# Last pass: one of five parts subtracted by TensorE in its banks and multiplied from there by VectorE

### What does this kernel compute?

```python
# x: (4, 64, 400, 400) f32
center = einsum('nchw,oc->nohw', x, w_center)
step = relu(einsum('nchw,oc->nohw', x, w_step))
prob = sigmoid(einsum('nchw,oc->nohw', x, w_prob))          # one channel
offset = transpose(center * step, (0, 2, 3, 1))
# each pixel writes its own coordinates to the pixel at its rounded offset;
# the last writer wins; x is sampled bilinearly at the coordinates so found
sampled = grid_sample_bilinear(x, grid)
proped = sampled * prob + x * (1.0 - prob)
return x * prob + proped * (1.0 - prob)
```

### What was edited?

The last of the five parts of a tile (`j = 4`) is no longer a transposition. TensorE first multiplies the matching pixels of `f` by a negated identity into the half of `ps_a` and then adds the transposed sampled rows, as ordinary products with the identity, so the half holds s - f. VectorE multiplies that part straight out of `ps_a`, and then the first four parts from SBUF. The last pass over the tile is unchanged.

```diff
+BARE = (PARTS - 1) * PART
...
+        minus = sb("minus", [P, P])
...
+                    def turn_difference(j):
+
+                        pe.wait_ge(s_df, g * PARTS + (j - 1))
+                        flat = flat_a[:, (k * PARTS + j) % 2]
+                        by_pixel = ring[:, k % XRING, :].rearrange("p (q r) -> p r q", r=RUN)
+                        for at, size in ((0, 4), (4, 1)):
+                            pe.matmul(flat[:, at * P:(at + size) * P].rearrange("p (r q) -> p r q", r=size), minus[:, :],
+                                      by_pixel[:, j * PART + at:j * PART + at + size, :], start=True, stop=False)
+                        for r in range(PART):
+                            mm = pe.matmul(flat[:, r * P:(r + 1) * P], sampled[:, j * PART + r, :], ident[:, :],
+                                           start=False, stop=r in (3, PART - 1))
+                        mm.then_inc(s_st, 1)
...
-                    for j in range(2, PARTS):
+                    for j in range(2, PARTS - 1):
                         turn(j)
+                    turn_difference(PARTS - 1)
...
-                    for j in range(PARTS):
+                    for j in range(PARTS - 1):
                         dve.wait_ge(s_st, g * PARTS + (j + 1))
...
                             ALU.subtract).then_inc(s_df, 1)
+                    dve.wait_ge(s_gq, (g + 1) * STEPS)
+                    dve.wait_ge(s_st, (g + 1) * PARTS)
+                    o_runs, z_runs = (ap.rearrange(by_run, r=RUN) for ap in (o, zbuf[:, k % 2, :]))
+                    nc.vector.scalar_tensor_tensor(
+                        o_runs[:, :, BARE:RUN], z_runs[:, :, BARE:RUN], 0.25,
+                        flat_a[:, (k * PARTS + PARTS - 1) % 2, 0:PART * P].rearrange("p (r q) -> p q r", r=PART),
+                        ALU.subtract, ALU.mult).then_inc(s_df, 1)
+                    dve.wait_ge(s_df, g * PARTS + (PARTS - 1))
+                    ins = nc.vector.scalar_tensor_tensor(o_runs[:, :, 0:BARE], z_runs[:, :, 0:BARE], 0.25,
+                                                         o_runs[:, :, 0:BARE], ALU.subtract, ALU.mult)
+                    own3.done(ins)
                     dve.wait_ge(s_df, (g + 1) * PARTS)
-                    dve.wait_ge(s_gq, (g + 1) * STEPS)
-
-                    ins = nc.vector.scalar_tensor_tensor(o, zbuf[:, k % 2, :], 0.25, o, ALU.subtract, ALU.mult)
-                    own3.done(ins)
                     dve.wait_ge(s_dve3, g + 1)
                     nc.vector.tensor_tensor(o, f, o, ALU.subtract).then_inc(s_o, 1)
...
+            prepare(ts(minus[:, :], ident[:, :], -1.0, None, ALU.mult))
```

### Where does the old version spend its time?

How to read it: one execution, slowest core, us unless ns; L and a number is a source line. 1 busy time by engine, 2 the same in 40 slices (tenths; PEclk the granted TensorE clock), 3 DMA queues, 4 the chain that set the end, 5 groups by cost and what they waited for, 6 DMA issues and landing times.

```text
span 2215.5 us, 27369 instructions
## 1 busy us (share of the span) xinstructions
PE 1778.9 (80%) x9000; PEld 1067.4 (48%) x9000; DVE 1678.6 (76%) x2564; ACT 1308.5 (59%) x1674; POOL 355.1 (16%) x307
## 2 busy tenths in 40 slices
PE   6989799878588798842788787888878888888886
PEld 3555455545355455421455455455445444445543
DVE  4443662575775762479999988899989999999998
ACT  5867666667466666522455555655565655665554
POOL 0000000030000525410555355610000000000000
PEclk9999999999799899976899999999999999999998
DMA  7999999999799999983899999999999999999996
GB/s 295 390 381 409 404 391 396 403 373 343 263 348 382 401 387 400 395 315 126 332 425 424 425 426 427 423 428 429 429 426 429 428 428 430 429 430 429 428 428 266
DMA packets 168839, 859.78 MB, mean 388 GB/s; under 512 B 40017, under 2 KB 76658, under 8 KB 117532
## 3 DMA queue, kind: packets, MB, share of 16 engines
q1 hardware_dynamic: 144636, 683.91, 77.2%
q10 hardware_dynamic: 14400, 163.85, 17.4%
q0 software_dynamic: 9696, 10.68, 1.5%
HBM read 513.07 MB, written 348.45 MB: 389 GB/s over the span
## 4 chain that ended last, share of the span: by engine, by line
DMA 32%; PE 29%; DVE 23%; issue 9%; SPq 4%; ACT 1%; DVEq 0%; ACTq 0%; POOLq 0%
DMA fbuf<-sampled_rows 18%; DMA ring<-x 11%; PE ps_a L691 6%; DVE obuf L1332 6%; PE ps_a L662 5%; PE ps_b L698 5%; DVE obuf L1324 4%; PE ps_a L642 4%; PE ps_b L632 4%; DVE first_only L1332 3%; PE ps_b L662 3%; DVE first_only L1324 2%; DMA steps<-obuf 2%; PE ps_b L642 2%; SPq L440 2%
## 5 line engine op out<-in xcount | busy, mean ns | idle before, releaser
L793 ACT ACTIVATE zbuf<-ps_b 128x800 f32<-128x800 f32 x400 | 329.3, 823 | 504.3 <-PE ps_b L698 487.8
L691 PE MATMUL ps_a<-ident,fbuf 128*128 128x128 f32 x2500 | 381.3, 295 | 281.0 <-DMA fbuf<-sampled_rows 132.5
L698 PE MATMUL ps_b<-ring,w_gt 128*128 128x400 f32 x1600 | 595.2, 518 | 4.8 <-ACT zbuf L793 4.7
L691 PEld LDWEIGHTS ps_a<-ident,fbuf 128*128 128x128 f32 x2500 | 289.5, 148 | 406.5 <-DVE obuf L1324 223.8
L698 PEld LDWEIGHTS ps_b<-ring,w_gt 128*128 128x128 f32 x1600 | 298.7, 197 | 249.7 <-ACT zbuf L793 88.7
L796 ACT ACTIVATE zbuf<-zbuf,mhalf 128x800 f32<-128x800 f32 x400 | 385.1, 963 | 13.0
L1324 DVE TENSOR_TENSOR obuf<-ps_a,ring 128x640 f32<-128x640 f32 x335 | 263.6, 820 | 41.6 <-PE ps_a L691 27.0
L771 ACT COPY fbuf<-ps_a 128x1024 f32<-128x1024 f32 x200 | 199.5, 1016 | 115.2 <-PE ps_a L662 115.1
L662 PE MATMUL ps_a<-first_only,mix 128*128 128x512 f32 x532 | 251.6, 605 | 9.9 <-ACT first_only L731 9.2
L1332 DVE SCALAR_TENSOR_TENSOR obuf<-zbuf,obuf 128x3200 f32<-128x3200 f32 x67 | 234.0, 3493 | 6.8
L1335 DVE TENSOR_TENSOR obuf<-ring,obuf 128x3200 f32<-128x3200 f32 x67 | 234.0, 3492 | 2.3
(11 more groups left out here) (193 smaller groups left out, 1673.2 us busy)
## 6 DMA issues: line engine op xcount, KB each, us to landing
ring<-x SPq DMA_DIRECT2D x200, 1600.0 KB, 17.1
fbuf<-sampled_rows SPq DMA_DIRECT2D x100, 1600.0 KB, 24.1
sampled_rows<-fbuf SPq DMA_DIRECT2D x100, 1536.0 KB
out<-obuf ACTq DMA_DIRECT2D x67, 1600.0 KB, 11.7
out<-first_only ACTq DMA_DIRECT2D x33, 1600.0 KB, 11.7
products<-first_only SPq DMA_DIRECT2D x384, 25.0 KB
first_only<-products SPq DMA_DIRECT2D x48, 200.0 KB
sampled_rows<-fbuf SPq DMA_DIRECT2D x100, 64.0 KB
```

Of the source, the lines that this page charges most:

```text
L691: mm = pe.transpose(flat[:, r * P:(r + 1) * P], sampled[:, j * PART + r, :], ident[:, :])
L698: mm = pe.matmul(ps_b[:, (j % 2) * 2 + h, 0:W], w_gt[:, :], f[:, j * HALF + h, :], start=True, stop=True)
L793: nc.scalar.activation(rows, ps_b[:, (j % 2) * 2:(j % 2) * 2 + HALF, 0:W], ACT.Sigmoid).then_inc(s_sg, 1)
```

### How long did it take before?

| | before |
|---|---|
| time, median of 3 runs | 2213.63 us |
| the profiled execution's own time | 2217.05 us |
| its span in the trace | 2215.5 us |
| TensorE busy (matmul) | 1778.9 us, 80% |
| VectorE busy | 1678.6 us, 76% |
| ScalarE busy | 1308.5 us, 59% |
| DMA, mean over the span | 388 GB/s |
| chain of waits | DMA 32%, PE 29%, DVE 23%, issue 9%, SPq 4% |

### What happened to the run time?

Change in run time: +8.1%.

| | before | after |
|---|---|---|
| time, median | 2213.63 us | 2394.9 us (5 runs, 2392.05 to 2396.86) |
| span of the profiled execution | 2215.5 us | 2390.5 us |
| TensorE busy (matmul) | 1778.9 us, 80% | 2033.4 us, 85% |
| VectorE busy | 1678.6 us, 76% | 1602.3 us, 67% |
| DMA, mean over the span | 388 GB/s | 360 GB/s |

The change makes the kernel slower: 1.081 of the time before, 95% interval 1.0798 to 1.0823. The forecast was 2292 us, 2255 to 2335: the right way, and less than half the size.

A forecast was written before the change was run, and what follows sets the result against it. It took the transfers, 11.5 us a tile, to hold the period before, and then VectorE's 10.4 us plus about 1.9 us stand-still: with small waits 12.4 against about 11.6, over 100 tiles plus 80 us, 2292 us, range 2255 to 2335.

The forecast's parts named there:

- The transfers hold the period before the change: Last pass before the change: transfers need 11.5 us a tile, VectorE 11.1 us, so shortening VectorE alone could give almost nothing.
- VectorE's work is 10.4 us a tile: VectorE in the last pass: 11.1 us a tile falls to 10.4 us, the other multiplication shrinking by some 0.67 us.
- The five ordinary products take 1.2 to 1.55 us: TensorE's last part: five products of 128 columns, two instructions each, 1.2 us by columns or 1.55 us at the transposes' pace.
- The products with the negated identity take 1.2 us: TensorE's last part: the negated tile, 640 columns twice, priced at the gates' 0.93 ns a column, takes 1.2 us.
- The last part lies on the path: TensorE's last part takes 2.4 to 2.75 us instead of 0.77; after its fourth subtraction VectorE stands still 1.6 to 2.0 us.
- The cycle is 12.4 us against 11.6: Cycle of one tile: 10.4 plus about 1.9 us, with small waits 12.4, against about 11.6 before; transfers hide none of it.
- the 0.1 us of small waits: Cycle of one tile: small waits were to bring it from 12.3 us to 12.4 us.
- The strongest way to the other side: TensorE's last part takes 1.4 us, the saved 0.67 us pays the stall: 2208 us; faster by over 0.2% had chance 0.05.

The follow-up runs named there:

- VectorE's side of the change alone: Changed kernel with the last part a plain transposition again, without the subtraction of f; VectorE still multiplies it straight from the bank, then the other four: 2216.17 us, 1.0003 of before.

### Why the prediction had the direction and missed the size

The kernel went from 2213.63 to 2394.9 us, 181 us more, where 80 more were forecast. The main cause is shown: TensorE reads f for its subtraction with a step of 100 bytes, which makes these products take 2.53 us a tile, and VectorE waits for them. With neighbouring values read in their place, and nothing else changed, they took 1.35 us and the kernel 2274.3 us. So 121 of the 181 us are the step. With the products of f left out altogether the kernel took 2217.0 us, so 57 us more are these products even with neighbouring values; the rest of their 1.35 us a tile is hidden, because without them the transfers hold the period. The 3 us that are left for the rest of the change are within the noise (1.0009 of before, interval 0.9998 to 1.0019).

- **The transfers hold the period before the change, and less work on VectorE gives almost nothing.** Right. With VectorE's side of the change alone its busy time fell from 281 to 262 us of 300, the transfers stayed at 428 GB/s, and the time was 1.0003 of before (0.9992 to 1.0014).
- **VectorE's work is 10.4 us a tile.** Right; it was 10.3. The multiplication out of the bank took 0.82 us for 640 elements, as long as the subtraction that it replaces, and the other one 2.82 us.
- **The five ordinary products take 1.2 to 1.55 us.** Right for the products alone: 1.38 us with the products of f left out. Behind the products of f they added 1.13 us. Five transposes, of one instruction each and not two, take 0.77 us.
- **The products with the negated identity take 1.2 us, at the 0.93 ns a column of the gates.** This is the step that failed. They took 2.53 us, 1.98 ns a column; with neighbouring values they took 1.35 us. The price was carried over from an instruction of the same type, array and source, whose operand lay otherwise: the gates read rows whole, the new products every 25th value. Steps of 8, 20 and 100 bytes gave 664, 1122 and 1120 ns for one instruction of 512 columns, neighbours 645. The Trainium skill, page "Advanced Engine Details and Errata", section "Memory Cachelines", says that SBUF has lines of 16 bytes, that at least two accesses must fall on a line to hide the memory's latency, and that an access that goes to a different line each time is penalised. The four measured layouts agree with that: 8 bytes give two values to a line, 20 bytes one. That the lines are the reason is not shown by itself; how a step of 12 or 16 bytes does, no run here shows. The diff shows the step (`p (q r) -> p r q` with 25 for `r`), so this could have been asked before the result.
- **The last part lies on the path, and VectorE stands still 1.6 to 2.0 us.** The place is right and the size follows from the step above: 3.00 us. With neighbouring values it was 1.82 us, inside what was forecast, and the time of 2274.3 us inside the range of 2255 to 2335.
- **The cycle is 12.4 us against 11.6, and the transfers hide none of the rest.** The cycle was 13.31 us. Before, 26 tiles in 300 us make 11.54. The difference, 1.77 us for each of 100 tiles, is 177 of the 181 us. Counted from the first to the last of ScalarE's sigmoids, the last pass took 1202 us before and 1376 us after, so 174 of the 175 us between the two profiled spans lie in it. Against the 12.4 us, the stand-still is 1.1 us longer, VectorE's work 0.1 us shorter, and the 0.1 us of small waits did not come. The transfers fell to 361 GB/s and hid nothing, as forecast.
- **The strongest way to the other side: plain products as fast as transposes, a last part of 1.4 us and 2208 us.** The 1.4 us doesn't follow from the prices given: 1.2 us for the negated tile and 0.77 us for five transposes are 2.0. The plain products alone took 1.38 us and were not as fast as transposes. That a last part of 1.4 us costs nothing was right, though: with the products of f left out the last part was that long, VectorE stood still for 0.75 us, and the time of 2217.0 us was the same as before.

VectorE's order was judged too simply as well. The prediction blamed the stand-still on the multiplication out of the bank being first. With the long one first, and all else as in the change, that stand-still went, and the kernel still took 2329.7 us, with a cycle of 12.78 us. The long multiplication needs all of ScalarE's results for the tile, and put first it stands between them and the freeing of the half of the banks: its 2.75 us came into the chain, ahead of the second transposed part, the gates and ScalarE's next rounds. VectorE then waited 2.02 us before the third part and 0.66 us before the long multiplication. Of the 181 us the order alone gave back 65; they were not measured together with the 121 us of the step, and as both shorten the same stand-still the two are not to be added.

### What carries over to other kernels?

Price a product by an existing one only if its moving operand lies in memory in the same way; look at the step in bytes in the access pattern before taking nanoseconds a column from another row. Before moving work between engines, find what holds the period: here the transfers did, so the 0.7 us taken from VectorE were worth nothing, while the work added to TensorE stood on a chain where both engines take turns on two halves of the banks. A wait filled by reordering can come back elsewhere if the reordering delays the freeing of a buffer.

### What did the runs show of the hardware?

- TensorE reading f32 from SBUF: 1.35 us for 2 x 640 columns of neighbours, 1.40 us with a step of 8 bytes, 2.52 with 20 and 2.53 with 100. These four layouts show two levels, and between 20 and 100 bytes no growth with the step. The Trainium skill, page "SBUF — State Buffer", section "Door 1: The DMA port swizzle (why `[64,N]` ≈ `[32,N]`)", has the same line of 16 bytes, which agrees with a change of level between 8 and 20. The granted clock doesn't explain it: it was 0.99 in the 300 us from 1600 on both with neighbours and with 100 bytes.
- VectorE's subtraction out of the bank kept its 0.82 us, before and after the change. The fourth one of a tile runs in part beside TensorE's reads of f with a step of 100 bytes, and none took longer than 0.83 us.
- An ordinary f32 product of 128x128 is two instructions, a transpose one. Five products took 1.38 us alone and added 1.13 us behind other products; five transposes took 0.77 us.
- The share of busy DMA engines was 1.01 at 428 GB/s, where the transfers set the pace, and still 0.96 at 361 GB/s, where they did not. The rate and the time from issue to landing (21.5 to 23.5 us against 10.8) told the two cases apart.
